# One-step banks for scores and exponentials, two-bank pairs for the row maxima: PSUM given out anew in a hybrid convolution and attention kernel

### Which function is being tuned?

```python
x = x + _L0_conv_ref(_gn(x), ...)
t = _to_tokens(x)                                   # 16 x 1024 x 128
t = t + _L1_attn_ref(_ln_t(t), ...)
t = t + _L1_ffn_ref(_ln_t(t), ...)
...
dots = jnp.einsum('bhid,bhjd->bhij', q, k) * scale  # 1024 x 1024 for each of 8 heads
attn1 = jax.nn.softmax(dots, axis=-1)
out1 = jnp.einsum('bhij,bhjd->bhid', attn1, v)
```

### What was edited?

The scores of one step take banks 0 and 1, one head each, and the exponential is now one instruction of 512 columns for each bank instead of one of 1024 for both. Each score product waits for the exponential that last read its bank, and TensorE issues the scores one step ahead instead of two. The whole scores take two pairs of banks (2 and 3, 4 and 5), used in turn; VectorE takes one maximum over the 1024 columns of a pair, straight into `row_max`, and the joining of two half maxima is gone. Counts of the semaphores follow.

```diff
--- before.py
+++ after.py
@@ -204,7 +204,6 @@
 
         norm6 = sb("norm6", [P, 2, TILES, 6])
         norm_v = sb("norm_v", [P, 2, 8, TILES])
-        half_max = sb("half_max", [P, HALVES, STEPS])
         row_max = sb("row_max", [P, STEPS])
         max_parts = sb("max_parts", [GROUP_ROWS, 3, P], BF16)
         max_rest = sb("max_rest", [GROUP_ROWS, P])
@@ -298,7 +297,7 @@
         t2_in = [big_part(TOK).bitcast(F32) for _ in range(6)] + [part(TOK) for _ in range(T2_BUFS - 6)]
 
         ps = ctx.enter_context(nc.psum_tensor("ps", [P, 8, BANK], F32))
-        M_BANK, O_BANK, SIDE_BANK = 4, 6, 7
+        E_BANK, M_BANK, O_BANK, SIDE_BANK = 0, 2, 6, 7
         T_BANK, F_BANK, S_BANK, Y_BANK = 0, 2, 6, 7
         side = ps[:, SIDE_BANK, :]
         side_tiles = side.rearrange("p (t c) -> p t c", c=P)
@@ -344,7 +343,6 @@
         stack_in = [[sem(f"stack_in{n}{g}") for g in range(GROUPS)] for n in range(2)]
         full_ready = sem("full_ready")
         max_done = sem("max_done")
-        max_joined = sem("max_joined")
         max_step = sem("max_step")
         max_split = sem("max_split")
         shift_in = sem("shift_in")
@@ -445,7 +443,7 @@
             def load_stacks(k, g):
                 sp.wait_ge(rows_out, (k + 1) * ROWS_INC)
                 if k >= 2:
-                    sp.wait_ge(score_ready, (k - 2) * STEPS + (g + 1) * STEPS // 2)
+                    sp.wait_ge(score_ready, 2 * (k - 2) * STEPS + (g + 1) * STEPS)
                 heads = slice(g * GROUP, (g + 1) * GROUP)
                 for stk, rows in ((q_stack, q_rows), (k_stack, k_rows)):
                     by_row = rows.rearrange("s (d h) t -> (s d) h t", h=HEADS)
@@ -477,7 +475,7 @@
                     load_stacks(it + 2, 0)
                 if it == IMAGES - 1:
                     sp.wait_ge(side_free, side_at["vz", IMAGES - 1, 3] + 1)
-                    sp.wait_ge(score_ready, (IMAGES - 1) * STEPS)
+                    sp.wait_ge(score_ready, 2 * (IMAGES - 1) * STEPS)
                     sp.dma_start(w_in_raw, a["w_in"]).then_inc(w_raw_in, 16)
                     sp.dma_start(w_out_raw, a["w_out"]).then_inc(w_raw_in, 16)
                     sp.wait_ge(w_low, 2)
@@ -500,7 +498,7 @@
             sp.wait_ge(fill_done, (EXPERTS + 1) * 16)
             for k in range(TOP):
                 sp.wait_ge(sent[k], IMAGES * SENT_INC)
-            sp.wait_ge(score_ready, IMAGES * STEPS)
+            sp.wait_ge(score_ready, 2 * IMAGES * STEPS)
             sp.wait_ge(value_done, IMAGES * UNITS)
             sp.wait_ge(w_saved, 32)
             for b in range(BLOCKS):
@@ -742,16 +740,16 @@
                 h, t = divmod(n, TILES)
                 if n % GROUP_ROWS == 0:
                     pe.wait_ge(stack_in[k % 2][h // GROUP], (k // 2 + 1) * STACK_INC)
+                unit = k * STEPS + n
+                if unit >= 2:
+                    pe.wait_ge(max_done, unit - 1)
                 for c in range(HALVES):
-                    unit = k * 2 * STEPS + 2 * n + c
-                    if unit >= 2:
-                        pe.wait_ge(max_done, unit - 1)
-                    pe.matmul(ps[:, M_BANK + c, :], q_stack[k % 2][0:SHIFT_ROW, h, t * P:(t + 1) * P],
-                              k_stack[k % 2][0:SHIFT_ROW, h, c * BANK:(c + 1) * BANK], start=True,
-                              stop=True).then_inc(full_ready, 1)
+                    mm = pe.matmul(ps[:, M_BANK + 2 * (n % 2) + c, :], q_stack[k % 2][0:SHIFT_ROW, h, t * P:(t + 1) * P],
+                                   k_stack[k % 2][0:SHIFT_ROW, h, c * BANK:(c + 1) * BANK], start=True, stop=True)
+                mm.then_inc(full_ready, 1)
 
             def turn_maxima(k, g):
-                pe.wait_ge(max_joined, 2 * k + g + 1)
+                pe.wait_ge(max_done, k * STEPS + (g + 1) * GROUP_ROWS)
                 pe.wait_ge(side_free, side_at["max", k, g])
                 pe.matmul(ps[0:GROUP_ROWS, SIDE_BANK, 0:P], row_max[:, g * GROUP_ROWS:(g + 1) * GROUP_ROWS], ident[:, :],
                           start=True, stop=True).then_inc(side_ready, 1)
@@ -762,14 +760,17 @@
                     pe.wait_ge(shift_in, (2 * k + g + 1) * SHIFT_INC)
                 for i in range(2):
                     h = g * GROUP + 2 * p + i
-                    mm = pe.matmul(ps[:, 2 * (s % 2) + i, :], k_stack[k % 2][:, h, t * P:(t + 1) * P],
-                                   q_stack[k % 2][:, h, c * BANK:(c + 1) * BANK], start=True, stop=True)
-                mm.then_inc(score_ready, 1)
+                    if k * STEPS + s:
+                        pe.wait_ge(exp_done, 2 * (k * STEPS + s) - 1 + i)
+                    pe.matmul(ps[:, E_BANK + i, :], k_stack[k % 2][:, h, t * P:(t + 1) * P],
+                              q_stack[k % 2][:, h, c * BANK:(c + 1) * BANK], start=True, stop=True).then_inc(score_ready, 1)
 
             def values(k, u):
                 g, c, t = u // 16, u // 8 % 2, u % TILES
                 if u == 0:
                     pe.wait_ge(side_free, side_at["vz", k, 3] + 1)
+                if u == UNITS - 1 and k == IMAGES - 1:
+                    pe.wait_ge(exp_done, 2 * IMAGES * STEPS)
                 if t == 0 and 4 * k + u // TILES:
                     pe.wait_ge(o_copied, 4 * k + u // TILES)
                 for r in range(GROUP):
@@ -842,12 +843,10 @@
             for it in range(-1, IMAGES + 1):
                 here, nxt, prep, post = 0 <= it < IMAGES, it + 1 < IMAGES, it + 2 < IMAGES, it >= 1
                 for s in range(STEPS):
-                    if here:
-                        pe.wait_ge(exp_done, it * STEPS + s + 1)
-                    if here and s + 2 < STEPS:
-                        scores(it, s + 2)
-                    if nxt and s + 2 >= STEPS:
-                        scores(it + 1, s + 2 - STEPS)
+                    if here and s + 1 < STEPS:
+                        scores(it, s + 1)
+                    if nxt and s + 1 == STEPS:
+                        scores(it + 1, 0)
                     if nxt:
                         full_scores(it + 1, s)
                     if here and s % 2:
@@ -1008,11 +1007,12 @@
 
             def weights(k, s):
                 u, p = divmod(s, 2)
-                act.wait_ge(score_ready, k * STEPS + s + 1)
                 if p == 0 and k * UNITS + u >= 2:
                     act.wait_ge(value_done, k * UNITS + u - 1)
-                act.activation(probs[:, u % 2, 2 * p:2 * p + 2, :], ps[:, 2 * (s % 2):2 * (s % 2) + 2, :], ACT.Exp,
-                               scale=DH ** -0.5).then_inc(exp_done, 1)
+                for i in range(2):
+                    act.wait_ge(score_ready, 2 * (k * STEPS + s) + i + 1)
+                    act.activation(probs[:, u % 2, 2 * p + i, :], ps[:, E_BANK + i, :], ACT.Exp,
+                                   scale=DH ** -0.5).then_inc(exp_done, 1)
 
             def copy_o(k, n):
                 act.wait_ge(value_done, k * UNITS + (n + 1) * TILES)
@@ -1186,14 +1186,11 @@
                     last.then_inc(done, 1)
 
             def maximum(k, n):
-                for c in range(HALVES):
-                    dve.wait_ge(full_ready, k * 2 * STEPS + 2 * n + c + 1)
-                    dve.tensor_reduce(half_max[:, c, n:n + 1], ps[:, M_BANK + c, :], AX.X, ALU.max).then_inc(max_done, 1)
-
-            def join(k, g):
-                at = slice(g * GROUP_ROWS, (g + 1) * GROUP_ROWS)
-                dve.wait_ge(max_done, k * 2 * STEPS + (g + 1) * STEPS)
-                dve.tensor_tensor(row_max[:, at], half_max[:, 0, at], half_max[:, 1, at], ALU.max).then_inc(max_joined, 1)
+                if n % GROUP_ROWS == 0 and k:
+                    dve.wait_ge(side_ready, side_at["max", k - 1, n // GROUP_ROWS] + 1)
+                dve.wait_ge(full_ready, k * STEPS + n + 1)
+                at = M_BANK + 2 * (n % 2)
+                dve.tensor_reduce(row_max[:, n:n + 1], ps[:, at:at + 2, :], AX.XY, ALU.max).then_inc(max_done, 1)
 
             def shift(k, g):
                 turned_max = ps[0:GROUP_ROWS, SIDE_BANK, 0:P]
@@ -1321,8 +1318,6 @@
                 moments_of(x_tok, 0, c, side_at["turn_x", 0, c], bn1_done)
             for it in range(-1, IMAGES + 1):
                 here, nxt, prep, post = 0 <= it < IMAGES, it + 1 < IMAGES, it + 2 < IMAGES, it >= 1
-                if here:
-                    join(it, 1)
                 for s in range(STEPS):
                     if nxt:
                         maximum(it + 1, s)
@@ -1342,8 +1337,6 @@
                     for c in range(HALVES):
                         if post and s == AT_OUT[c]:
                             add_attention(it - 1, c)
-                    if nxt and s == STEPS // 2 - 1:
-                        join(it + 1, 0)
                     if nxt and s == AT_MAX0:
                         shift(it + 1, 0)
                     if it == IMAGES - 1 and s == AT_BIAS:
```

### What did one profiled run look like?

The page is one execution under the profiler, slowest core; times in us unless marked ns, Lnnn a source line. Parts: engine busy times, 40 slices in busy tenths (PEclk is TensorE's granted clock), DMA queues, the critical chain, the costliest instruction groups (busy, mean ns, idle before and its releaser), DMA issues.

```text
span 2641.3 us, 33081 instructions
## 1 busy us (share of the span) xinstructions
PE 2193.3 (83%) x11536; PEld 899.3 (34%) x11536; DVE 1934.7 (73%) x3599; ACT 1358.1 (51%) x1807; POOL 1123.7 (43%) x1247
## 2 busy tenths in 40 slices
PE   0388999999999999999999999999999817778744
PEld 0113223232323333332323333332323216666633
DVE  7288788888888888888888888888785136677632
ACT  0105566666666565666666565666657604444420
POOL 3222031615344352616243443516314355677764
PEclk9979999999999999999999999999999959999975
DMA  5330122213131222223131212232201227777759
GB/s 182 95 96 25 50 71 65 83 47 105 28 102 33 97 65 80 74 65 105 25 105 33 97 57 73 65 89 77 56 15 50 88 93 230 246 214 220 210 158 339
DMA packets 109926, 264.83 MB, mean 100 GB/s; under 512 B 23048, under 2 KB 40912, under 8 KB 103184
## 3 DMA queue, kind: packets, MB, share of 16 engines
q1 hardware_dynamic: 87872, 209.99, 26.0%
q0 software_dynamic: 17280, 35.95, 4.0%
q10 hardware_dynamic: 4608, 16.78, 1.7%
HBM read 154.63 MB, written 111.56 MB: 101 GB/s over the span
## 4 chain that ended last, share of the span: by engine, by line
PE 49%; DVE 27%; POOL 7%; DMA 6%; issue 6%; ACT 3%; SPq 2%; POOLq 0%; DVEq 0%; ACTq 0%
DVE half_max L1191 20%; PE ps L776 16%; PE ps L749 12%; PE ps L765 11%; POOL y_dram L673 5%; DMA region<-xs_dram 3%; DVE region L1242 2%; PE ps L726 2%; DMA region<-y_dram 2%; ACT region L1014 1%; PE ps L734 1%; PE ps L808 1%; PE ps L738 1%; DVE norm L1184 1%; PE ps L896 1%
## 5 line engine op out<-in xcount | busy, mean ns | idle before, releaser
L1191 DVE TENSOR_REDUCE half_max<-ps 128x1 f32<-128x512 f32 x2048 | 1297.9, 682 | 331.7 <-PE ps L749 324.5
L1014 ACT ACTIVATE region<-ps 128x1024 f32<-128x1024 f32 x1024 | 1023.7, 1025 | 533.8 <-PE ps L765 533.6
L749 PE MATMUL ps<-big 96*128 96x512 bf16 x2048 | 697.1, 392 | 133.9 <-DVE half_max L1191 82.7
L765 PE MATMUL ps<-big 99*128 99x512 bf16 x2048 | 614.6, 382 | 15.1 <-ACT region L1014 14.4
L776 PE MATMUL ps<-region 128*32 128x512 f32 x4096 | 546.3, 605 | 0.1
L749 PEld LDWEIGHTS ps<-big 96*128 96x128 bf16 x2048 | 199.1, 97 | 588.8 <-DVE half_max L1191 428.6
L765 PEld LDWEIGHTS ps<-big 99*128 99x128 bf16 x2048 | 153.4, 98 | 532.9 <-ACT region L1014 267.7
L673 POOL DMA_INDIRECT y_dram<-region x284 | 272.3, 959 | 120.0 <-issue 83.2
L560 POOL TENSOR_TENSOR norm_v<-norm 128x8 f32<-128x8 f32 x32 | 6.8, 211 | 737.2 <-DVE norm L1184 737.2
L619 POOL DMA_INDIRECT xs_dram<-region,slot x256 | 256.3, 1001 | 81.2 <-issue 71.8
L1395 DVE TENSOR_TENSOR big<-ps,big 128x512 fp32r<-128x512 f32 x71 | 49.1, 691 | 122.7 <-ACT big L1072 109.3
(11 more groups left out here) (184 smaller groups left out, 2199.8 us busy)
## 6 DMA issues: line engine op xcount, KB each, us to landing
big<-w_dram SPq DMA_DIRECT2D x71, 514.0 KB, 3.7
big<-q_rows SPq DMA_DIRECT2D x32, 768.0 KB, 5.7
big<-k_rows SPq DMA_DIRECT2D x32, 768.0 KB, 8.1
region<-xs_dram SPq DMA_DIRECT2D x71, 264.0 KB, 3.5
region<-y_dram SPq DMA_DIRECT2D x16, 1024.0 KB, 10.7
q_rows<-q_parts SPq DMA_DIRECT2D x16, 768.0 KB
k_rows<-k_parts SPq DMA_DIRECT2D x16, 768.0 KB
region<-in_x ACTq DMA_DIRECT2D x16, 512.0 KB, 4.5
```

The source lines that it names most:

```text
L749: pe.matmul(ps[:, M_BANK + c, :], q_stack[k % 2][0:SHIFT_ROW, h, t * P:(t + 1) * P], k_stack[k % 2][0:SHIFT_ROW, h, c * BANK:(c + 1) * BAN ...
L765: mm = pe.matmul(ps[:, 2 * (s % 2) + i, :], k_stack[k % 2][:, h, t * P:(t + 1) * P], q_stack[k % 2][:, h, c * BANK:(c + 1) * BANK], start= ...
L1014: act.activation(probs[:, u % 2, 2 * p:2 * p + 2, :], ps[:, 2 * (s % 2):2 * (s % 2) + 2, :], ACT.Exp, scale=DH ** -0.5).then_inc(exp_done, 1)
L1191: dve.tensor_reduce(half_max[:, c, n:n + 1], ps[:, M_BANK + c, :], AX.X, ALU.max).then_inc(max_done, 1)
```

### How long did it take before?

| | before |
|---|---|
| median of three runs | 2648.99 us |
| the profiled execution's own time | 2643.19 us |
| its span in the profile | 2641.3 us |
| busy, TensorE matmul (PE) | 2193.3 us, 83% |
| busy, VectorE (DVE) | 1934.7 us, 73% |
| busy, ScalarE (ACT) | 1358.1 us, 51% |
| busy, GpSimd (POOL) | 1123.7 us, 43% |

### Faster or slower?

Change in run time: -3.2%.

The kernel takes 2562.79 us (median of 8 runs, 2560.14 to 2564.88), against 2647.09 us before (8 runs): a ratio of 0.9678, 95% interval 0.9661 to 0.9696. It is faster by 84 us; 44 us were forecast. The time lies inside the forecast range of 2555 to 2670 us, near its lower end. The profiled execution took 2566.16 us, with a span of 2564.3 us.

A forecast was written before the change was run, and what follows sets the result against it. VectorE's maxima and TensorE, waiting for each other, were taken as the bound. Fifteen images at 115 us against some 118 give about 45 us, the first round gains 8, the last loses 10: 2605 us, range 2555 to 2670.

The forecast's parts named there:

- the maxima and not the exponentials set the pace before: Steps at 100 to 2060 us: 512-column maxima take 81.8 of 120 us; exponentials are waited for only 0.4 us.
- 4.2 us in 120 us on the matmul's own row: Kernel before, whole scores: TensorE's outright wait for VectorE's maxima, read as 4.2 us of the 120 us for 64 steps.
- one wide maximum saves some 10 us of VectorE work an image: Row maxima: one over 1024 columns costs about 1.2 us instead of 1.36, some 10 us less VectorE work an image.
- a pair of steps without side work takes 3.35 us after: Attention after: 1.75 us of matmuls, scores 0.43 us and two exponentials of 0.6 make at least 3.35 us for two steps.
- The 3.6 us for a pair with side work: Attention after: some 23 of 32 pairs have about 0.9 us of side work in the even step and take 3.6 us.
- the time of an image before, "some 118": Kernel before, one image's attention beside the next image's maxima: some 118 us, against which 115 us after was set.
- 115: Kernel after, one image: 9 x 3.35 + 23 x 3.6 = 113, with a few waits 115 us.
- the first round gains 8 us and the last image loses 10: Both ends: the first round, maxima alone, gains about 8 us; the last, without maxima, loses about 10.
- The strongest way to the other side: Every pair of steps: exponentials, not maxima, become the wait, 3.8 us each, kernel 2700 us; slower overall was given 0.23.
- 0.84 ns a column had been taken over from ScalarE: VectorE's maxima: assumed to cost what ScalarE's copy and exponential do, 0.84 ns a column and about 0.17 us fixed.

### Why the direction was right and the size was half

The main cause: two more PSUM banks between TensorE and the row maxima. With the score part of the change alone (two single banks for the scores, an exponential for each, scores one step ahead), on the two banks that the whole scores had before, the kernel took 2664.82 us (1.0031 of before); with a third single bank in the ring of the maxima 2572.65 us (0.9704); with four, still read by two maxima of 512 columns, 2559.56 us (0.9646). The whole change took 2562.79 us (0.9678). The single wide maximum, which is the other half of the change to the maxima, brought nothing: with it but with one pair of banks the kernel took 2864.91 us.

In what follows a round is one image's attention beside the next image's maxima. There are fifteen; ahead of them stands a first round of maxima alone, behind them the last image without maxima. Point by point:

- That the maxima and not the exponentials set the pace before was right. With half the columns left out of every maximum, the fifteen rounds of the kernel before took 114.7 us less, and those of the kernel after only 15.7 us less. But the wait was read too small: 4.2 us in 120 us on the matmul's own row, where the weight loads of the same products waited 23.4 us for the maxima; they wait 0.3 us after. The page "Perfetto Trace Analysis" of the Trainium skill (Identifying Performance Opportunities, Optimization Strategy) says that the same gap repeating, on the engine that ought to be full, can mean that SBUF or PSUM has too little room for the next tile. The trace agrees: in 21 of the 64 steps from 1000 to 1120 us the weight load of the second product of whole scores sat idle for 0.50 us.
- That one wide maximum saves some 10 us of VectorE work an image came from the rows' durations (145 ns a step, 64 steps, 9.3 us). Back-to-back rows overlap, and the work saved was about 4 us: VectorE was busy for 106.4 of 120 us with two maxima on two pairs of banks and for 102.3 with one. No term of the forecast's sum rested on it, and it brought nothing: the rounds took 114.1 and 114.5 us.
- That a pair of steps without side work takes 3.35 us after was right: the chain shows 3.32 us, from the last exponentials through scores, whole scores, values and scores to the next. The 3.6 us for a pair with side work mixed two kinds: pairs with 512-column projections mostly took 3.69 us, before and after, since their matmuls fill them, and most pairs with four transposes took 3.3 us, no more than a plain pair. A few pairs took 4.2 to 5.5 us.
- **The step that failed is the time of an image before, "some 118".** Fifteen rounds took 1799.5 us, 120.0 each, and the prediction itself had named 120 us for 64 steps. It set a modelled time after against a number before for which it gave no working. After, a round took 114.0 us and not 115. The two errors, 2.0 and 1.0 us an image, make 44 us over fifteen images, which is just the part of the 89.2 us that was missed. Had the loop of before been added up as that of after was (3.52 us for a plain pair, and up to 5.5 us where VectorE also had statistics, a scan or output scaling to do), it would have shown what the deeper ring could give back.
- That the first round gains 8 us and the last image loses 10 had both directions right and both sizes too small: 12.9 gained, 21.8 lost, and 3.3 us lost in the expert blocks, which the sum had left out. These errors pull the other way by 10 us, so the total looks nearer to the forecast than the rounds were. In the last image there are no whole scores to fill the wait, and a plain pair became the loop exponentials, score, values, score, 1.09 + 0.05 + 0.39 + 1.00 + 0.34 + 0.02 = 2.89 us, where before it had taken 2.0 to 2.4. The granted clock in this stage fell from 0.98 to 0.89 of the 2.4 GHz level. With the score part alone, whose last image does the same work, it was 0.95 and the stage took 102.8 us: so some 18 of the 21.8 us belong to the shorter lead, and the other 3.7 go with the lower clock. The last three pairs after took 3.68, 4.19 and 3.97 us at a granted clock of 0.61, against 2.88 each with the score part alone, at 1.00. Why the clock fell is not shown.
- The strongest way to the other side, the exponentials as the wait in every pair at 3.8 us and 2700 us in all, did not come about, though in the plain pairs they did become the wait. Scores now wait 41.6 us in 120 us for the exponentials (15.7 before), yet a plain pair takes 3.32 us by that loop, less than the 3.52 by the one it replaced. That is where the rest of the ring's gain ended: a wait of 23.4 us, part of it under running matmuls, went away and the rounds became shorter by 6.0 us.

### What carries over to other kernels?

When two engines hand a buffer to and fro and one of them has other work in between, count the buffers before the instructions: here one more PSUM bank in the ring was worth 3.3 points of time (1.0031 to 0.9704 of before), and one wide instruction that took 0.06 us less of VectorE a step than two was worth nothing. Look for the wait on the weight-load row too. Take what a joined instruction saves from busy time and not from mean durations, since rows back to back overlap. And add up the loop of the kernel before from its chain of waits exactly as you add up the one after, since the forecast is the difference of the two.

### What was not expected of the hardware?

- VectorE's maximum out of PSUM took 417, 681 and 1217 ns for 256, 512 and 1024 columns: 1.03 to 1.05 ns a column and about 0.15 us fixed, where 0.84 ns a column had been taken over from ScalarE (595 and 1025 ns for 512 and 1024).
- Two maxima of 512 columns back to back took 1.30 us in the chain, not 2 x 681 ns, so that joining them into one of 1217 ns saves 0.08 us and not 0.15.
- Two exponentials of 512 columns back to back took 1.09 us in the chain, not 2 x 595 ns: splitting one of 1024 columns (1.025 us) costs 0.07 us when nothing comes between them.
- A shorter lead for the scores cost the fifteen full rounds nothing (1797.3 against 1799.5 us) as long as another loop was longer; only the last image, without that loop, showed its price, 102.8 against 84.7 us.
